# Attention by pairs of heads, with the row index innermost

## The chip, the cores and the metric

The kernel runs on one core of a Trainium2 chip. The metric is the time of one execution on the device, in microseconds.

## What is computed

A gated block: a causal long convolution in place of attention, then a mixture of experts. With x of 8 batches × 128 × 256, cut to what matters:

```python
# attention: k = v = ctx, q = layernorm(x); 16 heads of 8 rows, L = 256
kv  = einsum('bhil,bhjl->bijhl', k_, v_)             # products of the rows of a head
y   = causal_convolution(kv, ssm_kernel[h])           # along l, by head
out = y + kv * D[h]
out = einsum('bijhl,bhil->bjhl', out, q_)             # times q, summed over i
x = x + tanh(g_xattn) * out
# experts on layernorm(x): 32 experts, 4 for each token, capacity 128, and a shared expert
x = x + tanh(g_ffn) * (inp + experts + sigmoid(..) * shared)
```

`kv` is symmetric in its two rows i and j, so the kernel forms 48 of the 64 products of a head: low × low (16), low × high (16), high × high (16), where low are rows 0 to 3 and high rows 4 to 7.

## The kernel before

All work is written out by hand for each engine, with semaphores. The 8 batches go in two halves of four (g = 0, 1). A half has 16 heads, in four chunks (`hc`) of four.

Attention, for each head (a "unit" v = 0 to 31): the products `kv` of a chunk are formed by `product` (line 257) from `ctxT`, in three instructions of 512 elements for each partition; VectorE forms chunks 0 and 1 of the first half, GpSimd the other six (`pairs`). The Toeplitz weights `toep` of a head get the skip weight D on their diagonal: ScalarE makes the diagonals from `skip_sb` (line 400), GpSimd adds them (`add_skip`, line 284). TensorE's `unit` (lines 909 and 910) multiplies both, 48 × 8 = 384 and 192 columns, into one of four banks. VectorE's `unit_mul` reads the bank and multiplies by the queries `qT` into `prod` (lines 604 and 606: 128, 128 and 256 elements); `unit_sum` adds over the eight rows (line 614). For eight of the 32 heads GpSimd adds instead, in three halvings (`sum_unit`, lines 303 to 307). `prod` has three buffers, `kv` six.

In these tiles the index of the batch and sequence block (n, eight values) is innermost, so that the sum's index i is a step away from it: `prod` is written at a step of eight elements and read contiguously by the sum.

The engines' queues are in program order. GpSimd's order is a written list: the skips, the products by chunk, sums between them, then `low_part` (line 296, the low parts of the shared expert's weights in two-part form), `count_choices` and `scale_rows`. Between the units of the second half TensorE does the transposes of the first half's result (`out_T`, line 923), its normalised rows (`rows_T`, line 931), the router's `logits` and the first of the shared expert's products (`sh_gu(0)`, line 987). VectorE's part of the first half (`add_out`, `out_stats`, `norms`, `stage_lo`, `choose`, `sh_mul(0)`) stands between its units. When the last unit is summed, `out_T(2)` and `out_T(3)` transpose the second half's result; the rest of the routing, the shared expert, the 32 experts and the last additions follow.

SyncE issues the loads in a written order; the skip weights and a part of x are issued by ScalarE. A memory of zeros (`zeros`) is sent to `y_dram`, to which the experts' rows are later scattered.

Of the kernel before, what the change touches and what calls it, by code (L numbers as in the profile page):

```python
# [9 lines left out]
def build(nc, x, ctx, g_xattn, g_ffn, ker, skip, w_norm, w_router, w_gu, w_down, sw_gate, sw_up,  # L10
# [30 lines left out]
    with ExitStack() as es:  # L41
        sb = lambda name, shape, dt=F32: es.enter_context(nc.sbuf_tensor(name, shape, dt))
        sem = lambda name: es.enter_context(nc.semaphore(name))
        bank = [es.enter_context(nc.psum_tensor(f"bank{i}", [P, 512], F32)) for i in range(8)]
# [7 lines left out]
        zeros = sb("zeros", [P, D])  # L52
# [13 lines left out]
        kv = sb("kv", [P, KR, NE, QH * NC])  # L66
# [31 lines left out]
        with ExitStack() as first_use:  # L98
            early = lambda name, shape: first_use.enter_context(nc.sbuf_tensor(name, shape, F32))
            q_sb = early("q_sb", [P, B, L])  # L100
            ctxT = early("ctxT", [P, Q, HC, HD, QH * NC])
            qT = early("qT", [P, Q, P, NC])
            oT = early("oT", [P, Q, NC, P])
            prod = early("prod", [P, 3, HD, NC, HD])
# [5 lines left out]


        sgu_raw = wgu[:].rearrange("p r n c f -> p (r n c f)")[:, 0:4 * FS].rearrange("p (n c f) -> p n c f", n=2, c=2)
        toep_flat = toep[:].rearrange("p h l -> p (h l)")
        kv_flat = kv[:].rearrange("p k e n -> p (k e n)")
# [62 lines left out]
        on_pool = (8, 11, 14, 16, 19, 22, 25, 28)  # L177
        by_pool = lambda v: sum(u < v for u in on_pool)
        by_dve = lambda v: v - by_pool(v)
# [11 lines left out]
        def _(sp):  # L191
# [5 lines left out]
            for n in range(1, HC):  # L197
# [16 lines left out]
                         zeros[:].unsqueeze(1).broadcast_to((P, TOPK * B, D))).then_inc(y_zeroed, 16)  # L214
# [37 lines left out]
        def product(eng, g, hc, n, done):  # L252

            c = ctxT[:, g, hc]
            low, high = c[:, 0:LO], c[:, LO:HD]
            rows, cols = ((low, low), (low, high), (high, high))[n]
            eng.tensor_tensor(  # L257
                kv[:, (g * HC + hc) % KR, n * LO * LO:(n + 1) * LO * LO].rearrange("p (i j) n -> p i j n", i=LO),
                rows.unsqueeze(2).broadcast_to((P, LO, LO, QH * NC)),
                cols.unsqueeze(1).broadcast_to((P, LO, LO, QH * NC)), ALU.mult).then_inc(done, 1)  # L260

        @block.gpsimd
        def _(pool):
# [14 lines left out]
            nc.gpsimd.memset(zeros[:], 0.0).then_inc(pool_step, 1)  # L278
# [20 lines left out]
            def sum_unit(v):  # L299
                pool.wait_ge(unit_read, v + 1)  # L300
                g, h = divmod(v, UNITS)
                p = prod[:, v % 3]
                nc.gpsimd.tensor_tensor(p[:, :, :, 0:4], p[:, :, :, 0:4], p[:, :, :, 4:8], ALU.add).then_inc(halved, 1)
                pool.wait_ge(halved, 2 * by_pool(v) + 1)
                nc.gpsimd.tensor_tensor(p[:, :, :, 0:2], p[:, :, :, 0:2], p[:, :, :, 2:4], ALU.add).then_inc(halved, 1)
                pool.wait_ge(halved, 2 * by_pool(v) + 2)
                nc.gpsimd.tensor_tensor(oT[:, g, :, h * HD:(h + 1) * HD].rearrange("p n j -> p j n"), p[:, :, :, 0],
                                        p[:, :, :, 1], ALU.add).then_inc(oT_shared, 1)
# [46 lines left out]
            sum_unit(8)  # L355
            pairs(1, 1, (0, 1))
            sum_unit(11)
            pairs(1, 1, (2,))
            pairs(1, 2, (0,))
            sum_unit(14)  # L360
            pairs(1, 2, (1, 2))
            sum_unit(16)
            pairs(1, 3, (0, 1, 2))
            sum_unit(19)
            low_part(0)
            low_part(1)
            sum_unit(22)
            low_part(2)
            low_part(3)
            sum_unit(25)  # L370
            count_choices(0)
            sum_unit(28)
# [17 lines left out]
        def _(act):  # L390
            A = nc.scalar.activation
            act.dma_start(x_sb[:, GB:QB], x[:, GB:QB]).then_inc(in_x[1], 16)
            act.dma_start(skip_sb[:], skip).then_inc(in_skip, 16)
# [18 lines left out]
            def transposed_out(g):  # L412
                for lb in range(NB if g else 1):
                    act.wait_ge(t_in, NB * g + lb + 1)
                    A(qT[:, g, :, lb * QB:(lb + 1) * QB], PREP[NB * g + lb][:].rearrange("p (b n) -> p n b", b=QB),
                      ACT.Copy).then_inc(t_out, 1)
# [137 lines left out]
        def _(dve):  # L554
# [33 lines left out]
            def unit_mul(v):  # L588
                g, h = divmod(v, UNITS)
                dve.wait_ge(unit_done, v + 1)  # L590
# [5 lines left out]
                if v - 3 in on_pool:  # L596
                    dve.wait_ge(oT_shared, by_pool(v - 2))
                elif v >= 3:
                    dve.wait_ge(oT_ready, by_dve(v - 2))
                q = qT[:, g, h * HD:(h + 1) * HD]  # L600
                o = unit_bank(v)[:, 0:NE * NC].rearrange("p (i j n) -> p i j n", j=LO, n=NC)
                to = prod[:, v % 3]
                for n in range(2):
                    V.tensor_tensor(to[:, 0:LO, :, n * LO:(n + 1) * LO].rearrange("p j n i -> p j i n"), o[:, n * LO:(n + 1) * LO],  # L604
                                    q[:, n * LO:(n + 1) * LO].unsqueeze(1).broadcast_to((P, LO, LO, NC)), ALU.mult)
                V.tensor_tensor(to[:, LO:HD].rearrange("p j n i -> p j i n"), o[:, LO:].rearrange("p i j n -> p j i n"),  # L606
                                q.unsqueeze(1).broadcast_to((P, LO, HD, NC)), ALU.mult).then_inc(unit_read, 1)

            def unit_sum(v):
                if v in on_pool:  # L610
                    return
                g, h = divmod(v, UNITS)
                dve.wait_ge(unit_read, v + 1)
                V.tensor_reduce(oT[:, g, :, h * HD:(h + 1) * HD].rearrange("p n j -> p j n"),
                                prod[:, v % 3], AX.X, ALU.add).then_inc(oT_ready, 1)
# [154 lines left out]
            def transposed_out():  # L770
                dve.wait_ge(t_in, 2)
                V.tensor_copy(qT[:, 0, :, QB:2 * QB], PREP[1][:].rearrange("p (b n) -> p n b", b=QB)).then_inc(t_out_dve, 1)
# [11 lines left out]
            dve.wait_ge(in_ctx[1], 16)  # L784
            product(V, 0, 1, 0, kv0_ready)
            product(V, 0, 1, 1, kv0_ready)
            for v in range(LAST):
                g, n = divmod(v, UNITS)
                unit_mul(v)
                if v:  # L790
                    unit_sum(v - 1)
                if g == 0:
                    if n == 0:
                        product(V, 0, 1, 2, kv0_ready)
                    if n == 3:
                        q_stats(2)
                    if n == 4:
                        q_ask(1)
                    if n == 5:
                        q_scales(1)  # L800
                    if n == 6:
                        dve.wait_ge(tanh_ready, 1)
                else:
                    if n == 2:
                        add_out(0)
                    if n == 3:
                        out_stats(0)
                        add_out(1)
                    if n == 4:
                        out_stats(1)  # L810
                        out_ask(0)
                    if n == 5:
                        norms(0)
                    if n == 9:
                        stage_lo(0)
                    if n == 10:
                        choose(0)
                    if n == 14:
                        sh_mul(0)
            unit_sum(LAST - 1)  # L820
# [57 lines left out]
        def _(pe):  # L878
# [15 lines left out]
            def unit(v):  # L894
# [6 lines left out]
                if g == 0 and hc < 2:  # L901
                    pe.wait_ge(kv0_ready, 3 * (hc + 1))
                else:
                    pe.wait_ge(kv_ready, 3 * (g * HC + hc - 1))
                if v >= 4:
                    pe.wait_ge(unit_read, v - 3)
                o = unit_bank(v)[:, 0:NE * NC].rearrange("p (e n) -> p e n", n=NC)
                pairs = kv[:, (g * HC + hc) % KR, :, hh * NC:(hh + 1) * NC]
                T.matmul(o, toep[:, h, 0:P], pairs, start=True, stop=False)  # L909
                T.matmul(o[:, :, QB:NC], toep[:, h, P:2 * P], pairs[:, :, 0:QB], start=False, stop=True).then_inc(unit_done, 1)  # L910

            def out_T(p):
                pe.wait_ge(oT_ready, by_dve(UNITS * (p // 2 + 1)))
                pe.wait_ge(oT_shared, by_pool(UNITS * (p // 2 + 1)))
# [53 lines left out]
            def sh_gu(v, parts=(0, 1)):  # L968
# [6 lines left out]
                if v == 1:  # L975
                    pe.wait_ge(unit_read, LAST - 2)
# [14 lines left out]
            def sh_dn(v):  # L991
                i, m = v % CH, rows_of(v % CH)
                pe.wait_ge(sa_ready, v + 1)
                if v == 0:
                    pe.wait_ge(unit_read, LAST)
# [11 lines left out]
            for v in range(LAST):  # L1007
                g, n = divmod(v, UNITS)
                unit(v)
                if v == 11:  # L1010
                    prepare_T(1)
                if g:
                    if n == 5:
                        out_T(0)
                        out_T(1)
                    if n == 10:
                        rows_T(0)
                        rows_T(1)
                    if n == 11:
                        logits(0)  # L1020
                    if n == 13:
                        sh_gu(0)
# [127 lines left out]
```

## Time and profile before

| | us |
|---|---|
| median of 3 runs | 216.48 (216.4 to 220.5) |
| the profiled execution | 217.74 |
| its span | 215.7 |
| TensorE busy | 188.1 |
| VectorE busy | 130.9 |
| GpSimd busy | 123.3 |
| ScalarE busy | 81.2 |

The busy times are means over stages with different limits: attention ends at about 75 us, the routing and the shared expert's first half at about 102, the experts at about 184.

### The profile page before, as it was taken

The numbers are of one execution on the slowest core, as the hardware profiler recorded it, in microseconds if no ns is written. First come the engines' busy times: TensorE is split into PE (matmuls) and PEld (weight loads), VectorE is DVE, ScalarE is ACT, GpSimd is POOL, SyncE is SP. The second block draws the span as 40 slices with busy tenths as digits, with TensorE's granted clock in tenths as the row PEclk, the third lists the DMA queues.
The fourth block names the chain that finished last, engine by engine and source line by source line (L and its number), as shares of the span: only waits on it lengthen the run. The fifth ranks groups of instructions, "written<-read, shape, count | busy, mean of one in ns | idle before, by whom it ended". The sixth has DMA issues, their size and how long they took to land.

```text
span 215.7 us, 3022 instructions
## 1 busy us (share of the span) xinstructions
PE 188.1 (87%) x900; PEld 143.0 (66%) x900; DVE 130.9 (61%) x352; ACT 81.2 (38%) x190; POOL 123.3 (57%) x140
## 2 busy tenths in 40 slices
PE   0098699883899699999999999999999998999991
PEld 0074366551577588878777777777777775888860
DVE  0889999999979897963425322232322233038885
ACT  2560158000482628520346444434444442811110
POOL 3289909999665608117777777777777543300000
PEclk9999759999699999999999999999999999999996
DMA  5899999500059982203359999998943211199602
GB/s 126 319 397 379 262 325 384 199 5 0 0 174 289 296 267 81 100 0 97 97 127 319 307 323 316 310 300 307 308 155 111 85 42 48 67 301 350 228 0 97
DMA packets 21263, 42.59 MB, mean 197 GB/s; under 512 B 3078, under 2 KB 14283, under 8 KB 21248
## 3 DMA queue, kind: packets, MB, share of 16 engines
q1 hardware_dynamic: 17600, 34.05, 48.3%
q0 software_dynamic: 3072, 8.08, 11.8%
q10 hardware_dynamic: 576, 0.27, 0.6%
q8 instruction: 7, 0.11, 0.2%
q14 instruction: 8, 0.07, 0.1%
HBM read 32.22 MB, written 10.49 MB: 198 GB/s over the span
## 4 chain that ended last, share of the span: by engine, by line
PE 70%; DVE 9%; POOL 9%; ACT 4%; issue 4%; DMA 3%; ACTq 0%; DVEq 0%; POOLq 0%
PE bank L1066 18%; PE bank L1087 13%; PE bank L987 11%; PE bank L1000 8%; POOL kv L257 7%; PE bank L909 6%; PE bank L1054 4%; PE bank L1078 3%; DMA skip_sb<-in_L_xattn_D 3%; PE bank L910 3%; POOL toep L284 2%; PE bank L940 2%; DVE x_sb L858 1%; DVE stats L626 1%; DVE prod L604 1%
## 5 line engine op out<-in xcount | busy, mean ns | idle before, releaser
L343 POOL DMA_INDIRECT y_scratch<-toep,row_to x32 | 32.3, 1009 | 16.9 <-ACT toep L490 10.4
L338 POOL DMA_INDIRECT toep<-z_scratch,row_of x32 | 31.9, 997 | 15.3 <-issue 7.9
L909 PE MATMUL bank<-kv,toep 128*128 128x384 f32 x64 | 30.9, 568 | 9.2 <-DVE prod L606 7.8
L756 DVE TENSOR_TENSOR act_u<-act_g,bank 128x176 f32<-128x176 f32 x32 | 10.8, 338 | 41.0 <-ACT act_g L484 41.0
L1066 PE MATMUL bank<-wgu,xeT 128*128 128x352 f32 x80 | 27.0, 460 | 0.0
L1000 PE MATMUL bank<-sdn,sa 128*128 128x256 f32 (+1 forms) x96 | 22.7, 381 | 0.0
L257 POOL TENSOR_TENSOR kv<-ctxT 128x512 f32<-128x512 f32 x18 | 22.6, 1284 | 0.1
L1087 PE MATMUL bank<-wdn,toep 88*128 88x256 f32 x80 | 20.8, 381 | 1.0 <-DVE toep L762 1.0
L762 DVE COPY toep<-bank 88x256 f32<-88x256 f32 x32 | 13.5, 421 | 13.4 <-PE bank L1078 13.4
L987 PE MATMUL bank<-xs_hi,sgu_hi 128*128 128x512 f32 (+1 forms) x48 | 20.4, 424 | 0.3 <-DVE prod L606 0.3
L909 PEld LDWEIGHTS bank<-kv,toep 128*128 128x128 f32 x64 | 11.7, 216 | 13.5 <-issue 10.2
L606 DVE TENSOR_TENSOR prod<-bank,qT 128x256 f32<-128x256 f32 x32 | 20.4, 638 | 0.0
L490 ACT ACTIVATE toep<-bank 128x256 f32<-128x256 f32 x32 | 12.3, 384 | 21.5 <-PE bank L1087 17.2
L910 PEld LDWEIGHTS bank<-kv,toep 128*128 128x128 f32 x64 | 13.6, 213 | 10.2 <-issue 3.0
L604 DVE TENSOR_TENSOR prod<-bank,qT 128x128 f32<-128x128 f32 x64 | 20.2, 397 | 0.1
L1000 PEld LDWEIGHTS bank<-sdn,sa 128*128 128x128 f32 (+1 forms) x96 | 17.8, 189 | 3.1 <-issue 0.3
L1087 PEld LDWEIGHTS bank<-wdn,toep 88*128 88x128 f32 x80 | 14.9, 189 | 6.5 <-DVE toep L762 1.5
L484 ACT ACTIVATE act_g<-bank 128x176 f32<-128x176 f32 x32 | 10.2, 318 | 23.7 <-PE bank L1066 23.5
L987 PE MATMUL bank<-xs_hi,sgu_lo 128*128 128x512 f32 (+1 forms) x48 | 18.8, 391 | 0.0
L987 PE MATMUL bank<-xs_lo,sgu_hi 128*128 128x512 f32 (+1 forms) x48 | 18.7, 390 | 0.0
L910 PE MATMUL bank<-kv,toep 128*128 128x192 f32 x64 | 17.4, 357 | 0.0
L1066 PEld LDWEIGHTS bank<-wgu,xeT 128*128 128x128 f32 x80 | 13.8, 193 | 4.2
(121 smaller groups left out, 326.8 us busy)
## 6 DMA issues: line engine op xcount, KB each, us to landing
wgu<-in_w_gate_up SPq DMA_DIRECT2D x10, 704.0 KB
kv<-in_w_gate_up SPq DMA_DIRECT2D x6, 704.0 KB
y_scratch<-zeros SPq DMA_DIRECT2D x1, 4096.0 KB, 25.7
kv<-y_scratch SPq DMA_DIRECT2D x8, 512.0 KB, 7.4
wdn<-in_L_ffn_w_down SPq DMA_DIRECT2D x10, 352.0 KB
kv<-in_L_ffn_w_down SPq DMA_DIRECT2D x6, 352.0 KB
toep<-in_L_xattn_ssm_kernel SPq DMA_DIRECT2D x3, 512.0 KB, 8.2
z_scratch<-z SPq DMA_DIRECT2D x2, 512.0 KB, 5.5
```

The lines of the kernel that those rows point to most:

```text
L257: eng.tensor_tensor(kv[:, (g * HC + hc) % KR, n * LO * LO:(n + 1) * LO * LO].rearrange("p (i j) n -> p i j n", i=LO), rows.unsqueeze(2).br ...
L338: nc.gpsimd.indirect_dma_start(xe[:, e % RX], None, z_dram, bass.IndirectOffsetOnAxis(ap=row_of[:, e:e + 1], axis=0)).then_inc(in_xe[e % R ...
L343: nc.gpsimd.indirect_dma_start(y_dram, bass.IndirectOffsetOnAxis(ap=row_to[:, e:e + 1], axis=0), ye[:, e % RY], None, bounds_check=TOPK * ...
L604: V.tensor_tensor(to[:, 0:LO, :, n * LO:(n + 1) * LO].rearrange("p j n i -> p j i n"), o[:, n * LO:(n + 1) * LO], q[:, n * LO:(n + 1) * LO ...
L606: V.tensor_tensor(to[:, LO:HD].rearrange("p j n i -> p j i n"), o[:, LO:].rearrange("p i j n -> p j i n"), q.unsqueeze(1).broadcast_to((P, ...
L762: V.tensor_copy(aT[:, e % 2].rearrange("p c t -> p (c t)"), bank[4 + e % 2][0:HALF, 0:2 * P]).then_inc(at_ready, 1)
L909: T.matmul(o, toep[:, h, 0:P], pairs, start=True, stop=False)
L910: T.matmul(o[:, :, QB:NC], toep[:, h, P:2 * P], pairs[:, :, 0:QB], start=False, stop=True).then_inc(unit_done, 1)
L987: last = T.matmul(to[v % 2][0:m], sgu[w][:, n, c, i * P:i * P + m], xs[a][:, c], start=(c == 0 and k == 0), stop=(c == 1 and k == 2))
L1000: last = T.matmul(B_ACC[j // 2][:, (j % 2) * D:(j % 2 + 1) * D], sa[0:m, v % 2, j * P:(j + 1) * P], sdn[0:m, i], start=(i == 0 and j % 2 = ...
L1066: last = T.matmul(bank[u][:, 0:2 * F].rearrange("p (n f) -> p n f", n=2), xeT[:, u, c], slot_gu(e // 2 % SLOTS)[:, u, :, c], start=(c == 0 ...
L1087: last = T.matmul(bank[7][:, 0:D], aT[:, e % 2, c], slot_dn(e // 2 % SLOTS)[:, e % 2, c], start=(c == 0), stop=(c == 1))
```

## The change

The tiles get the row indices innermost: `kv` is (entry of batch and block, 48 products), `ctxT` and `qT` have the eight rows innermost, `prod` is (pair, batch and block, j, i) for two heads at once, and i, the index of the sum, is innermost. The products of a chunk are still three instructions of 512 elements, in runs of four or eight.

A "unit" of VectorE and GpSimd is now a pair of heads (w = 0 to 15). VectorE's `units_mul` reads two neighbouring banks and takes four instructions (256, 128, 128 and 512 elements) where two heads took six; `units_sum` adds 1024 elements. GpSimd sums six of the 16 pairs (4, 6, 8, 10, 12, 14) where it summed eight of 32 heads. TensorE's matmuls keep their sizes; two banks are freed at a time.

Chunk 1 of the first half is formed by GpSimd, no longer by VectorE. The skip weights' load is ScalarE's first. `zeros` is a part of `xnT`, and so `rows_T_out` waits until the zeros have been sent. The steps between the heads move to the nearest pairs; `sh_gu(0)` is cut in two, its second half behind the last pair.

```diff
-        on_pool = (8, 11, 14, 16, 19, 22, 25, 28)
+        PAIRS = LAST // 2
+        on_pool = (4, 6, 8, 10, 12, 14)
         def product(eng, g, hc, n, done):
             c = ctxT[:, g, hc]
-            low, high = c[:, 0:LO], c[:, LO:HD]
-            rows, cols = ((low, low), (low, high), (high, high))[n]
+            if n == 0:
+                rows, cols, J, I = c[:, :, 0:LO], c[:, :, 0:LO], LO, LO
+            else:
+                rows, cols, J, I = c[:, :, LO + 2 * n - 2:LO + 2 * n], c, 2, HD
             eng.tensor_tensor(
-                kv[:, (g * HC + hc) % KR, n * LO * LO:(n + 1) * LO * LO].rearrange("p (i j) n -> p i j n", i=LO),
-                rows.unsqueeze(2).broadcast_to((P, LO, LO, QH * NC)),
-                cols.unsqueeze(1).broadcast_to((P, LO, LO, QH * NC)), ALU.mult).then_inc(done, 1)
+                kv[:, (g * HC + hc) % KR, :, n * LO * LO:(n + 1) * LO * LO].rearrange("p x (j i) -> p x j i", j=J),
+                rows.unsqueeze(3).broadcast_to((P, QH * NC, J, I)),
+                cols.unsqueeze(2).broadcast_to((P, QH * NC, J, I)), ALU.mult).then_inc(done, 1)
...
             add_skip(0)
             add_skip(1)
-            add_skip(2)
-            for hc in range(2, HC):
+            for hc in range(1, HC):
                 pairs(0, hc, (0, 1, 2))
                 add_skip(hc + 1)
...
+            act.dma_start(skip_sb[:], skip).then_inc(in_skip, 16)
             act.dma_start(x_sb[:, GB:QB], x[:, GB:QB]).then_inc(in_x[1], 16)
-            act.dma_start(skip_sb[:], skip).then_inc(in_skip, 16)
...
             def rows_T_out(g, n):
                 act.wait_ge(xnT_out, p + 1)
+                act.wait_ge(y_zeroed, 16)
...
+            def units_mul(w):
+                g, h = divmod(2 * w, UNITS)
+                dve.wait_ge(unit_done, 2 * w + 2)
...
+                V.tensor_tensor(to[:, :, :, 0:LO, 0:LO], o[:, :, :, 0:cut].rearrange("p u n (j i) -> p u n j i", j=LO),
+                                q[:, :, :, 0:LO].unsqueeze(3).broadcast_to((P, 2, NC, LO, LO)), ALU.mult)
+                for u in range(2):
+                    V.tensor_tensor(to[:, u, :, 0:LO, LO:HD], high[:, u, :, :, 0:LO].rearrange("p n j i -> p n i j"),
+                                    q[:, u, :, LO:HD].unsqueeze(2).broadcast_to((P, NC, LO, LO)), ALU.mult)
+                V.tensor_tensor(to[:, :, :, LO:HD], high, q.unsqueeze(3).broadcast_to((P, 2, NC, LO, HD)),
+                                ALU.mult).then_inc(unit_read, 1)
...
+                V.tensor_reduce(oT[:, g, :, h * HD:(h + 2) * HD].rearrange("p n (u j) -> p u n j", u=2),
+                                prod[:, w % 3], AX.X, ALU.add).then_inc(oT_ready, 1)
```

GpSimd's list behind the skips is now:

```python
pairs(1, 0, (0, 1, 2)); sum_units(4); pairs(1, 1, (0, 1, 2)); sum_units(6)
pairs(1, 2, (0, 1, 2)); pairs(1, 3, (0,)); sum_units(8); pairs(1, 3, (1, 2))
low_part(0); sum_units(10); low_part(1); low_part(2); low_part(3); sum_units(12)
count_choices(0); sum_units(14); scale_rows(0)
```

## Rows read from the trace of the kernel before

**Rows 1.** Stretches: length, then busy us (instructions) of each engine, clock, DMA

```profile
75.00:84.00 9.00, 8.84 (x47) 7.50 (x45) 8.29 (x22) 4.48 (x10) 2.24 (x2) 1.00 0.74 228
84.00:102.50 18.50, 18.50 (x143) 14.87 (x141) 11.41 (x34) 6.50 (x16) 8.46 (x9) 1.00 0.18 58
```

**Rows 2.** The chain that ended last: start us, us, what

```profile
1.17 5.65 DMA skip_sb<-in_L_xattn_D
...
64.55 2.73 PE bank L987 x12
67.28 0.65 PE bank L909 x2
67.93 0.33 PE bank L910 x2
...
69.80 1.28 ACT L472
71.09 0.61 ACT kv L472
...
74.57 0.67 PE bank L923 x4
```

**Rows 3.** Groups by line and form, 0 to 75 us: busy us, mean ns, idle before

```profile
L909 PE MATMUL bank<-kv,toep 128*128 128x384 f32 x64 | 30.9, 568 | 9.2 <-DVE prod L606 7.8 <-POOL kv L257 0.9 <-DVE kv L257 0.5
L257 POOL TENSOR_TENSOR kv<-ctxT 128x512 f32<-128x512 f32 x18 | 22.6, 1284 | 0.1
L606 DVE TENSOR_TENSOR prod<-bank,qT 128x256 f32<-128x256 f32 x32 | 20.4, 638 | 0.0
...
L296 POOL TENSOR_TENSOR sgu_lo<-wgu,sgu_hi 128x704 fp32r<-128x704 f32 x4 | 6.6, 1682 | 0.0
L303 POOL TENSOR_TENSOR prod<-prod 128x256 f32<-128x256 f32 x8 | 5.8, 729 | 7.9 <-DVE prod L606 7.9
...
L307 POOL TENSOR_TENSOR oT<-prod 128x64 f32<-128x64 f32 x8 | 3.3, 416 | 0.6
...
L772 DVE COPY qT<-bank 128x512 f32<-128x512 f32 x1 | 0.7, 692 | 0.9 <-PE bank L890 0.9
```

**Rows 4.** The page's slices (5.39 us each): granted TensorE clock and DMA share, in tenths

```profile
PEclk9999759999699999999999999999999999999996
DMA  5899999500059982203359999998943211199602
```

**Rows 5.** The timeline of VectorE: start us, us, instruction

```profile
17.61 0.61 DVE L604 TENSOR_TENSOR prod<-bank,qT 128x128 f32<-128x128 f32 x2
...
18.07 0.63 DVE L606 TENSOR_TENSOR prod<-bank,qT 128x256 f32<-128x256 f32 x1
...
18.53 0.66 DVE L614 TENSOR_REDUCE oT<-prod 128x64 f32<-128x512 f32 x1
...
19.11 0.62 DVE L604 TENSOR_TENSOR prod<-bank,qT 128x128 f32<-128x128 f32 x2
...
22.10 1.40 DVE L570 BATCH_NORM_STATS2 stats<-x_sb 128x6 f32<-128x256 f32 x4
...
71.72 0.69 DVE L741 TENSOR_TENSOR sa<-kv,bank 128x512 f32<-128x512 f32 x1 [0.48 <-ACT kv L472]
...
72.33 0.63 DVE L604 TENSOR_TENSOR prod<-bank,qT 128x128 f32<-128x128 f32 x2
```

**Rows 6.** The page's costliest groups: a product of VectorE with a bank

```profile
L756 DVE TENSOR_TENSOR act_u<-act_g,bank 128x176 f32<-128x176 f32 x32 | 10.8, 338 | 41.0 <-ACT act_g L484 41.0
```

**Rows 7.** The timeline of GpSimd

```profile
12.63 4.51 POOL L257 TENSOR_TENSOR kv<-ctxT 128x512 f32<-128x512 f32 x3
...
22.37 1.26 POOL L284 TENSOR_TENSOR toep<-toep,kv 128x512 f32<-128x512 f32 x1
```

**Rows 8.** The timeline of SyncE's queue: the issue of chunks 1 to 3

```profile
2.60 0.43 SPq L196 DMA_DIRECT2D ctxT<-in_ctx  x1
```

**Rows 9.** DMA issues: KB, us from issue to landing

```profile
ctxT<-in_ctx SPq DMA_DIRECT2D x1, 384.0 KB, 7.4
```

More of the change, by code:

```diff
@@ L43, in build @@
         sem = lambda name: es.enter_context(nc.semaphore(name))
-        bank = [es.enter_context(nc.psum_tensor(f"bank{i}", [P, 512], F32)) for i in range(8)]
+        banks = es.enter_context(nc.psum_tensor("banks", [P, 8, 512], F32))
+        bank = [banks[:, i] for i in range(8)]
         ident = sb("ident", [P, P])
@@ L175, in build @@
         B_ACC = (bank[4], bank[5])
-        on_pool = (8, 11, 14, 16, 19, 22, 25, 28)
-        by_pool = lambda v: sum(u < v for u in on_pool)
-        by_dve = lambda v: v - by_pool(v)
+        PAIRS = LAST // 2
+        on_pool = (4, 6, 8, 10, 12, 14)
+        by_pool = lambda w: sum(u < w for u in on_pool)
+        by_dve = lambda w: w - by_pool(w)
         block = es.enter_context(nc.Block())
@@ L354, in _ @@
             pairs(1, 0, (0, 1, 2))
[L355 to L364, printed above, removed]
+            sum_units(4)
+            pairs(1, 1, (0, 1, 2))
+            sum_units(6)
+            pairs(1, 2, (0, 1, 2))
+            pairs(1, 3, (0,))
+            sum_units(8)
+            pairs(1, 3, (1, 2))
             low_part(0)
+            sum_units(10)
             low_part(1)
-            sum_unit(22)
             low_part(2)
             low_part(3)
-            sum_unit(25)
+            sum_units(12)
             count_choices(0)
-            sum_unit(28)
+            sum_units(14)
             scale_rows(0)
@@ L595, in unit_mul @@
                     dve.wait_ge(t_out_dve, 1)
[L596 to L605, printed above, removed]
@@ L611, in unit_sum @@
                     return
[L612 to L615, printed above, removed]
+                g, h = divmod(2 * w, UNITS)
+                dve.wait_ge(unit_read, w + 1)
+                V.tensor_reduce(oT[:, g, :, h * HD:(h + 2) * HD].rearrange("p n (u j) -> p u n j", u=2),
+                                prod[:, w % 3], AX.X, ALU.add).then_inc(oT_ready, 1)
@@ L783, in _ @@
             transposed_out()
[L784 to L791, printed above, removed]
+            for w in range(PAIRS):
+                g, k = divmod(w, PAIRS // Q)
+                units_mul(w)
+                if g and k == 3:
+                    norms(0)
+                if w:
+                    units_sum(w - 1)
                 if g == 0:
-                    if n == 0:
-                        product(V, 0, 1, 2, kv0_ready)
-                    if n == 3:
+                    if k == 1:
                         q_stats(2)
-                    if n == 4:
                         q_ask(1)
-                    if n == 5:
+                    if k == 2:
                         q_scales(1)
-                    if n == 6:
+                    if k == 3:
                         dve.wait_ge(tanh_ready, 1)
                 else:
-                    if n == 2:
+                    if k == 1:
                         add_out(0)
-                    if n == 3:
                         out_stats(0)
                         add_out(1)
-                    if n == 4:
+                    if k == 2:
                         out_stats(1)
                         out_ask(0)
-                    if n == 5:
-                        norms(0)
-                    if n == 9:
+                    if k == 5:
                         stage_lo(0)
-                    if n == 10:
                         choose(0)
-                    if n == 14:
+                    if k == 7:
                         sh_mul(0)
-            unit_sum(LAST - 1)
+            units_sum(PAIRS - 1)
             sh_mul(1)
@@ L1006, in _ @@
             prepare_T(0)
[L1007 to L1010, printed above, removed]
+            for w in range(PAIRS):
+                g, k = divmod(w, PAIRS // Q)
+                unit(2 * w)
+                unit(2 * w + 1)
+                if w == 5:
                     prepare_T(1)
                 if g:
-                    if n == 5:
+                    if k == 1:
                         out_T(0)
                         out_T(1)
-                    if n == 10:
+                    if k == 5:
                         rows_T(0)
                         rows_T(1)
-                    if n == 11:
                         logits(0)
-                    if n == 13:
-                        sh_gu(0)
+                    if k == 6:
+                        sh_gu(0, (0,))
+            sh_gu(0, (1,))
             ranks(0)
```

87 lines of the change are left out of this document (47 added, 40 removed).

## The prediction, made before the changed kernel was run

> **What bounds the kernel now.** I read the busy time by stretch first, then the chain, the groups of the attention stage, the clock by slice and single instructions. From 75 us on TensorE is busy in 8.84 of 9.00 and 18.50 of 18.50 us [rows 1], so that everything behind the transposes of the second half's sums (`out_T(2)`, at 74.57 us [rows 2]) follows them at a fixed distance. The question is when `out_T(2)` can start. In front of it TensorE is not the limit: the first matmuls of its heads stood idle for 9.2 us, 7.8 of them until VectorE had read a bank [rows 3], and the granted clock falls in three slices (0.7, 0.5, 0.6) where it waited [rows 4]. VectorE is the limit. One head costs it three products and a sum: 17.61 to 18.53 us for the products, 0.92 us, and 0.58 us for the sum [rows 5]; a pair of heads takes 1.84 and 1.16. GpSimd has room: it stood 7.9 us ahead of its sums, waiting for VectorE [rows 3].
>
> **VectorE's products.** The old product of 256 elements lasts 638 ns [rows 3], whereas 176 contiguous ones from PSUM last 338 [rows 6] and 512 last 690 [rows 5]; these two give 1.05 ns for an element, so 256 contiguous ones should last about 422. What sets the old products apart is that they write every eighth element of `prod`. From start to start the contiguous 512 take 0.61 us (71.72 to 72.33 [rows 5]), which is 0.54 for the elements and 0.07 fixed. The new four of a pair (256, 128, 128, 512 elements, all writing runs of four or more) then take 0.34 + 0.20 + 0.20 + 0.61 = 1.35 us, 0.49 less than now, 7.8 us over 16 pairs. No row has this form, so the bounds are 1.84 (nothing gained) and 1.07 (elements alone); I take 1.35, by the row with a PSUM operand, an SBUF operand and a contiguous result.
>
> The two products of 128 read PSUM at a step of eight elements. The nearest row is the copy into `qT`, which reads at a step of 128 and takes 692 ns for 512 elements [rows 3], as the contiguous product does. The Trainium skill (Advanced Engine Details and Errata, section PSUM Cachelines) says that PSUM has lines of 8 bytes and that patterns without two neighbours in a row slow matmuls; the copy shows nothing like it for VectorE. If that held for VectorE too, the two would cost some 0.2 us more a pair, which is hidden below.
>
> The Trainium skill also gives a fixed cost for each VectorE instruction that reads PSUM (VectorE: DVE Perf Modes, section on the TRN2 errata): 120 cycles beside one for each element, at 0.96 GHz. By it, as an estimate, the old six products take 1.82 us, which agrees with the 1.84 of the rows, and the new four 1.57; but for 512 elements it gives 0.66 where the row has 0.61 [rows 5].
>
> **VectorE's sums and chunk products.** A sum of 1024 elements is two of 0.58 less one fixed part, 1.12 us. VectorE now has 10 pairs of them (11.2 us) for 24 heads (13.9 us). The three products of chunk 1 leave VectorE, 2 to 4 us. All in all it is freed of some 13 us, and stops being the limit.
>
> **GpSimd** takes the load: those three products, and the sums of six pairs for those of eight heads. A product costs (22.6 − 4.51) / 15 = 1.21 us undisturbed [rows 3, 7]. The first three, run beside VectorE's, took 4.51, so 0.9 us more [rows 7]. The new products have runs of four or eight and one operand repeated on the innermost index. The nearest row for short runs is the first halving: runs of four, 256 elements, 729 ns [rows 3], which would make 1.46 for 512 if it scaled; the other end, no penalty at all, is 1.21. I take 1.21: from 512 to 704 contiguous elements (1682 ns [rows 3]) an element costs 2.4 ns, and at that price 256 contiguous ones would last 0.60 and more, near the 0.73 of the short runs. A pair's sum has 512 elements at 1.21 to 1.46, 256 at 0.73 and 128 strided at 0.42 to 0.83 [rows 3]; with the waits between them I take 2.7 us.
>
> **The sum.** GpSimd can start chunk 1 when its input is there, 2.60 + 7.4 = 10.0 us [rows 8, 9]. From there to the last low part of the shared weights (`low_part(3)`, which TensorE's `sh_gu(0)` waits for) it has, in order and without a pause: 0.9 (beside VectorE's two products); 21 products, 25.4; three skips of four heads, 3 × 1.26 = 3.8 [rows 7]; the sums of pairs 4, 6, 8 and 10, 4 × 2.7 = 10.8; four low parts, 6.7 [rows 3]; and 0.9 more where VectorE's `stage_lo(0)` (two SBUF operands) falls beside a low part, priced by the 0.9 above. That makes 48.5, so 58.5 us.
>
> Behind it TensorE runs the gate half of `sh_gu(0)`, 1.37 (half of 2.73), pair 15, 2 × 0.98, the up half, 1.37 [rows 2], and the ranks, 0.35 with the hand-over: 63.6. On ScalarE follow the copy of the ranks (0.3 with hand-over), the table load, 1.28, and the first SiLU, 0.61 [rows 2]: 65.8. VectorE's `sh_mul(0)`, 0.61 [rows 5], now stands in front of the last pair's sum, 1.12, and with 0.2 for hand-overs `out_T(2)` starts at 67.7. That is 6.8 us ahead of 74.57 [rows 2].
>
> **What lies beside that path.** GpSimd reaches its first sum (pair 4) at 10.0 + 0.9 + 12 × 1.21 + 3.8 = 29.2 us. VectorE has read pair 4 by about 15.3 (the first two heads, as now) + 5 × 1.35 + 3 × 1.12 + 1.4 for the statistics of the second half [rows 5] and an estimated 1.5 for their small steps = 28.3. So 0.9 us is in hand; the later sums have 2 and more. While VectorE does those statistics, now all in one pair's turn, TensorE has no bank to write and idles for some 2 us; I expect the lower clock level there, as the slices show now [rows 4], so that one pair takes up to 3.9 us instead of 1.96; this uses up the margin. Banks come free by pairs, which costs nothing as long as TensorE has 1.96 us for a pair and VectorE about 2.5.
>
> The skip weights land 5.65 us after their issue at 1.17 [rows 2]; issued first they let ScalarE and thus the queries start up to 0.9 us earlier. The group of x behind them on that queue is issued some 0.45 us later. I count both at nothing, as GpSimd waits for its chunk until 10.0 anyway; without that cover they are worth up to 0.9 either way. `rows_T_out` gets a wait for the zero fill of `y_dram`; ScalarE's queue stands behind it and, through `xnT`, the logits. The DMA line is idle from slice 8 on, 43 us [rows 4], and `xnT` is written near 52, so it costs nothing; a fill that ended later would cost its lateness. The matmuls keep their sizes.
>
> **Forecast.** The profiled execution took 217.74 us for a span of 215.7; 6.8 less gives 210.9. It lies 1.3 above the median of the runs shown, 216.48, so for the median I say 209.7.
>
> **Rivals.** First, VectorE's products stay at 1.84 (the step of the write was not what made them slow). Then pair 4 is read 5 × 0.49 = 2.5 us later, 0.9 of it covered, and the last two pairs add 1.0: 2.6 lost, gain 4.2, 212.3 us. For it speaks that 128 elements go from start to start in about 0.23 us, little over my 0.20; against it the 638 ns.
>
> Second, on the other side: GpSimd pays for short runs with a repeated operand. All 21 products lie on the path, so each tenth of a microsecond costs 2.1 us; the gain is gone at 1.21 + 6.8 / 21 = 1.53 us a product. If GpSimd slows as VectorE does by its step (638 against 422, a factor of 1.5), a product takes 1.8, and the kernel 12.4 − 6.8 = 5.6 us more than before, 222.1. At the 1.46 of the halving rate the gain is 1.5, 215.0. Against it: the halving in runs of four shows hardly any penalty.
>
> Third, the disturbances that I added (0.9 twice) don't occur and a pair's sum takes 2.5: 2.6 earlier, gain 9.4, 207.1.
>
> Fourth, the change doesn't shorten the stage at all, since the low clock and VectorE's statistics stall GpSimd's sums again and again: 216.5, with little for it in the rows, as the sums behind pair 4 have time in hand.
>
> **Chances.** The forecast with the third rival, gains from 4.4 to 10.5: 0.65. The first rival, the 215.0 case and the fourth, within 2%: 0.23. The second at its full price: 0.12. Two per cent, 4.3 us, is about what a measurement of this kernel tells from no change. The range takes in the third rival with a microsecond to spare, 206, and goes up to 217, past the first and the fourth; the second at full price is left out, and little below.
>
> **What would show it.** Right: VectorE's four products at 1.3 to 1.5 us a pair from start to start; GpSimd without a pause of over 1 us from 10 to 58 us; its products at 1.2 us; `out_T(2)` near 68 and the same distance from there to the end. Wrong: GpSimd products above 1.5 us; GpSimd standing ahead of its sums for VectorE; TensorE at the low clock over several pairs; a stretch behind `out_T(2)` that is no longer dense on TensorE, so that the earlier start is given back.

## The result, and the profile after

| | before | after |
|---|---|---|
| median, us | 217.61 (20 runs) | 216.58 (20 runs) |
| profiled execution | 217.74 | 216.16 |
| its span | 215.7 | 213.9 |
| `out_T(2)` starts | 74.57 [rows 2] | 72.17 |

The ratio of after to before is 0.992, 95% interval 0.9891 to 0.9948: a gain of 0.8%, 1.7 us, where the forecast was 6.8 us. Medians are over all executions; ratios leave out those more than 1.5% above their kernel's fastest, and two of the kernels below (GpSimd's wait alone, chunk 1 on VectorE) were profiled in such an execution, so that of their traces only the first 20 us are read. `out_T(2)` came 2.4 us earlier, not 6.8. Behind it nothing changed: from there to the end of the span it was 141.1 us and is 141.7, and TensorE is as dense as in [rows 1]. The windows of after (columns as in [rows 1]):

```profile
75.00:84.00 9.00, 8.85 (x52) 7.79 (x51) 7.14 (x20) 6.19 (x13) 4.45 (x4) 1.00 0.38 131
84.00:100.40 16.40, 16.40 (x126) 12.86 (x125) 10.65 (x33) 4.79 (x13) 6.29 (x7) 1.00 0.21 65
```

So the loss lies in front of `out_T(2)`. The groups of after from 0 to 75 us, to be read beside [rows 3]:

```profile
L911 PE MATMUL banks<-kv,toep 128*128 128x384 f32 x64 | 29.0, 537 | 7.0 <-DVE prod L615 5.8 <-DVE kv L262 1.2
L262 POOL TENSOR_TENSOR kv<-ctxT 128x512 f32<-128x512 f32 x21 | 21.8, 1064 | 0.1
...
L623 DVE TENSOR_REDUCE oT<-prod 128x128 f32<-128x1024 f32 x10 | 12.1, 1210 | 0.0
...
L615 DVE TENSOR_TENSOR prod<-banks,qT 128x512 f32<-128x512 f32 x16 | 10.9, 681 | 0.0
L613 DVE TENSOR_TENSOR prod<-banks,qT 128x128 f32<-128x128 f32 x32 | 7.6, 280 | 0.0
L309 POOL TENSOR_TENSOR prod<-prod 128x512 f32<-128x512 f32 x6 | 7.6, 1272 | 6.6 <-DVE prod L615 6.6
L610 DVE TENSOR_TENSOR prod<-banks,qT 128x256 f32<-128x256 f32 x16 | 6.7, 418 | 6.4 <-PE banks L912 6.4
```

The instructions are about as short as forecast, GpSimd's products shorter. What stayed is the waiting: TensorE's heads still wait 5.8 us for VectorE to read a bank (7.8 before), and GpSimd still 6.6 us ahead of its sums (7.9 before). The timeline of VectorE says when (start us, us, instruction, idle time before it):

```profile
7.38 0.75 DVE L574 BATCH_NORM_STATS2 stats<-x_sb 128x6 f32<-128x256 f32 x2 [1.71 <-DMA x_sb<-in_x]
...
10.12 2.14 DVE L776 TENSOR_SCALAR q_sb<-x_sb,rq,nbq 128x256 f32<-128x256 f32 x2
12.17 3.20 DVE L262 TENSOR_TENSOR kv<-ctxT 128x512 f32<-128x512 f32 x2
...
19.51 0.42 DVE L610 TENSOR_TENSOR prod<-banks,qT 128x256 f32<-128x256 f32 x1 [3.54 <-PE banks L912]
19.85 0.48 DVE L613 TENSOR_TENSOR prod<-banks,qT 128x128 f32<-128x128 f32 x2
20.25 0.68 DVE L615 TENSOR_TENSOR prod<-banks,qT 128x512 f32<-128x512 f32 x1
...
48.72 0.17 DVE L643 TENSOR_SCALAR rv_in<-mv 128x4 f32<-128x4 f32 x1
48.80 1.66 DVE L644 TENSOR_SCALAR rv_in<-mv 128x4 f32<-128x4 f32 x1
...
70.30 0.69 DVE L750 TENSOR_TENSOR sa<-kv,banks 128x512 f32<-128x512 f32 x1 [2.44 <-ACT kv L476]
70.91 1.21 DVE L623 TENSOR_REDUCE oT<-prod 128x128 f32<-128x1024 f32 x1
```

and that of GpSimd:

```profile
10.02 3.13 POOL L262 TENSOR_TENSOR kv<-ctxT 128x512 f32<-128x512 f32 x3
...
23.79 3.04 POOL L262 TENSOR_TENSOR kv<-ctxT 128x512 f32<-128x512 f32 x3
32.52 1.27 POOL L309 TENSOR_TENSOR prod<-prod 128x512 f32<-128x512 f32 x1 [5.69 <-DVE prod L615]
...
48.76 1.67 POOL L301 TENSOR_TENSOR sgu_lo<-wgu,sgu_hi 128x704 fp32r<-128x704 f32 x1
...
52.80 4.96 POOL L301 TENSOR_TENSOR sgu_lo<-wgu,sgu_hi 128x704 fp32r<-128x704 f32 x3
```

The start is late: VectorE's first product runs at 19.51, in the kernel before at 15.99. From 10 to 15 us VectorE and GpSimd slow each other. VectorE loses more: two steps of the queries take 2.14 us and two chunk products 3.20, beside the chunk-1 products that GpSimd now has at that time. In the kernel before they took 1.27 and 1.28:

```profile
9.00 1.27 DVE L767 TENSOR_SCALAR q_sb<-x_sb,rq,nbq 128x256 f32<-128x256 f32 x2
10.19 1.28 DVE L257 TENSOR_TENSOR kv<-ctxT 128x512 f32<-128x512 f32 x2
...
15.99 0.61 DVE L604 TENSOR_TENSOR prod<-bank,qT 128x128 f32<-128x128 f32 x2
```

GpSimd loses 1.0: 3.13, 1.71 and 3.48 us for three products, a skip and three products, which take 3.04, 1.26 and 3.04 later on. At 48.80 a step on four elements (for each partition) lasts 1.66 us, as long as GpSimd's low part beside it (48.76 to 50.43). The Trainium skill (SBUF — State Buffer, section Who interferes with whom) has a rule that fits: VectorE and GpSimd share a pair of ports, and in a two-port mode, which a `tensor_scalar` can enter, the one that comes second is blocked for the whole instruction of the other. The trace agrees: 1.66 us, against 0.17 for its twin ahead of it.

TensorE's timeline shows what this does there:

```profile
51.92 0.88 PE L911 MATMUL banks<-kv,toep 128*128 128x384 f32 x2 [3.11 <-DVE prod L615]
...
60.50 1.49 PE L911 MATMUL banks<-kv,toep 128*128 128x384 f32 x2
61.78 0.85 PE L912 MATMUL banks<-kv,toep 128*128 128x192 f32 x2
62.17 0.88 PE L989 MATMUL banks<-xs_hi,sgu_hi 128*128 128x512 f32 x1
...
72.17 1.09 PE L925 MATMUL banks<-ident,oT 128*128 128x128 f32 x8 [1.30 <-DVE oT L623]
```

It idles 3.11 us, as it waits for the pair of products behind that step; then the granted clock falls towards the lower level (1.2 GHz) in two slices of the page (0.7 and 0.6, from 53.5 to 64.2 us; in the kernel before it fell from 21.6 to 32.3 and from 53.9 to 59.3 [rows 4]); a head that takes 0.97 us at full clock takes 1.7 at 60.50. GpSimd had the last low part done at 57.76; TensorE comes to `sh_gu(0)`, which needs it, only at 62.17.

```profile
PEclk9999999999769999999999999999999999999999
```

At the end, the last pair's sum (70.91) stands on VectorE behind `sh_mul(0)`, which waits for a table load and a SiLU of ScalarE; TensorE idles 1.30 us for it.

### The profile page after: what moved, and what is told of

Same layout as the page of the kernel before. It is cut to its first block, busy times and chain, and to the rows that moved or that the text cites. A ratio compares the mean times of both kernels' runs of the same rounds, so it can differ in the third digit from the quotient of the medians.

```text
span 213.9 us, 2959 instructions
## 1 busy us (share of the span) xinstructions
PE 186.1 (87%) x900; PEld 143.0 (67%) x900; DVE 120.2 (56%) x303; ACT 81.2 (38%) x190; POOL 125.0 (58%) x137
## 4 chain that ended last, share of the span: by engine, by line
PE 61%; DVE 18%; DMA 6%; POOL 6%; issue 5%; ACT 3%; ACTq 0%; DVEq 0%; POOLq 0%
PE banks L1069 12%; PE banks L989 12%; PE banks L1090 9%; PE banks L1002 8%; PE banks L911 8%; PE banks L912 4%; DMA y_scratch<-toep,row_to 3%; POOL y_scratch L350 3%; DMA x_sb<-in_x 3%; PE banks L1057 2%; POOL toep L345 2%; PE banks L1081 2%; DVE oT L623 2%; DVE prod L615 2%; DVE kv L262 2%
## 5 line engine op out<-in xcount | busy, mean ns | idle before, releaser
L345 POOL DMA_INDIRECT toep<-z_scratch,row_of x32 | 31.9, 996 | 15.3 <-issue 9.4
L911 PE MATMUL banks<-kv,toep 128*128 128x384 f32 x64 | 29.0, 537 | 7.0 <-DVE prod L615 5.8
L1069 PE MATMUL banks<-wgu,xeT 128*128 128x352 f32 x80 | 27.0, 460 | 0.0
L1002 PE MATMUL banks<-sdn,sa 128*128 128x256 f32 (+1 forms) x96 | 22.7, 382 | 0.0
L1090 PE MATMUL banks<-wdn,toep 88*128 88x256 f32 x80 | 20.9, 383 | 1.2 <-DVE toep L771 1.0
L262 POOL TENSOR_TENSOR kv<-ctxT 128x512 f32<-128x512 f32 x21 | 21.8, 1064 | 0.1
L989 PE MATMUL banks<-xs_hi,sgu_hi 128*128 128x512 f32 (+1 forms) x48 | 20.9, 435 | 0.0
L1002 PEld LDWEIGHTS banks<-sdn,sa 128*128 128x128 f32 (+1 forms) x96 | 17.9, 190 | 3.1 <-issue 0.3
L912 PEld LDWEIGHTS banks<-kv,toep 128*128 128x128 f32 x64 | 13.4, 209 | 9.7 <-issue 2.3
L989 PE MATMUL banks<-xs_lo,sgu_hi 128*128 128x512 f32 (+1 forms) x48 | 19.0, 395 | 0.0
L989 PE MATMUL banks<-xs_hi,sgu_lo 128*128 128x512 f32 (+1 forms) x48 | 18.9, 394 | 0.0
L911 PEld LDWEIGHTS banks<-kv,toep 128*128 128x128 f32 x64 | 11.6, 203 | 8.8 <-issue 7.0
L912 PE MATMUL banks<-kv,toep 128*128 128x192 f32 x64 | 17.1, 352 | 0.0
```

Source lines behind the costliest of these rows:

```text
L262: eng.tensor_tensor(kv[:, (g * HC + hc) % KR, :, n * LO * LO:(n + 1) * LO * LO].rearrange("p x (j i) -> p x j i", j=J), rows.unsqueeze(3). ...
L345: nc.gpsimd.indirect_dma_start(xe[:, e % RX], None, z_dram, bass.IndirectOffsetOnAxis(ap=row_of[:, e:e + 1], axis=0)).then_inc(in_xe[e % R ...
L912: T.matmul(o[:, QB:NC], toep[:, h, P:2 * P], pairs[:, 0:QB], start=False, stop=True).then_inc(unit_done, 1)
L989: last = T.matmul(to[v % 2][0:m], sgu[w][:, n, c, i * P:i * P + m], xs[a][:, c], start=(c == 0 and k == 0), stop=(c == 1 and k == 2))
L1002: last = T.matmul(B_ACC[j // 2][:, (j % 2) * D:(j % 2 + 1) * D], sa[0:m, v % 2, j * P:(j + 1) * P], sdn[0:m, i], start=(i == 0 and j % 2 = ...
L1069: last = T.matmul(bank[u][:, 0:2 * F].rearrange("p (n f) -> p n f", n=2), xeT[:, u, c], slot_gu(e // 2 % SLOTS)[:, u, :, c], start=(c == 0 ...
```

## The experiments

Four questions: is the late start the cause; which of its two parts; does the step that waits out a GpSimd instruction cost more than its 1.5 us; and does the order of the last sum matter. Three edits of the changed kernel, in these words below: *start* (ScalarE loads x ahead of the skip weights as before, and GpSimd waits with chunk 1 until VectorE has chunk 0), *step* (GpSimd starts its first low part behind VectorE's step), *sum* (the last pair's sum ahead of `sh_mul(0)`). Each ratio is to the kernel before measured beside it; the runs were taken on several occasions, so ratios compare better than medians. The expectations call the theory under test A and its rivals by further letters, anew in each.

**The start: x first.**

```diff
-            act.dma_start(skip_sb[:], skip).then_inc(in_skip, 16)
             act.dma_start(x_sb[:, GB:QB], x[:, GB:QB]).then_inc(in_x[1], 16)
+            act.dma_start(skip_sb[:], skip).then_inc(in_skip, 16)
```

> The changed kernel with ScalarE's two loads in the old order, x before the skip weights. Theory A (the loop of pairs starts late, and that delay lasts to the end; 1.9 us of it come from x landing at 7.4 us where it landed at 5.4): x lands at 5.4, the first products with q start near 17.5 us in place of 19.5, GpSimd's wait ahead of its first sum falls from 5.7 to below 4.5, out_T(2) starts at 70.0 to 70.8 in place of 72.2, the time is 1.3 to 2 us below the changed kernel. Theory B (the start is covered; the second half's chain through norms, logits and the last sums sets the time): the first products start earlier all the same, out_T(2) moves by less than 0.7 us.

**The start: GpSimd waits.**

```diff
             add_skip(1)
+            pool.wait_ge(kv0_ready, 3)
             for hc in range(1, HC):
```

> The changed kernel with one wait more: GpSimd starts the products of chunk 1 only when VectorE has formed those of chunk 0. Theory A: VectorE's normalisation of q (2.14 us for two) falls to 1.3 and its two products from 3.20 to 1.3, TensorE's first head starts near 13.4 us in place of 15.5, out_T(2) 1.3 to 2.2 us earlier, although GpSimd's products start 2.5 us later, since it has 5.7 us of waiting ahead of its first sum. Theory B: out_T(2) moves by less than 0.7 us. A third outcome, out_T(2) later by 1 us or more, would say that GpSimd's list is the limit as forecast.

**Both (the edit *start*).**

> Both edits, x first and GpSimd's wait. Theory A: the two delays add, the first products start near 15.5 us, GpSimd's wait ahead of its first sum falls to about 3, out_T(2) starts at 68 to 69.5, and the time is 2.7 to 4 us below the changed kernel, ratio to the kernel before 0.973 to 0.98. Theory B: below 1 us of gain over the changed kernel.

**The order of the loads alone, in the kernel before** (skip weights ahead of x).

> The kernel before with one part of the change alone, the skip weights loaded ahead of x. Theory A: x lands near 7.3 us in place of 5.4, TensorE's first head starts 1 us later (13.2 in place of 12.15), VectorE, which is the limit there, starts its loop up to 1 us later, and the time is 0.3 to 1.2 us above the kernel before. Rival (the order of the two loads does nothing, x is late for another reason): x lands at 5.4 to 5.9, no change.

Measured, ratio to before with its interval, and VectorE's first product: x first 214.68 us, 0.9851 [0.9799, 0.9903], 17.32 us; GpSimd waits 213.81 us, 0.9783 [0.9696, 0.987], 17.38 us; both 214.12 us, 0.9806 [0.9749, 0.9862], 16.25 us; the kernel before with the skip weights first 220.37 us, 1.0127 [1.0046, 1.0209], 17.09 us (15.99). Each half gives 2.1 to 2.2 us at the first product, both together 3.3. With GpSimd waiting, VectorE's two steps of the queries take 0.73 us and its two products 1.29; with x first alone the products still take 2.97. The order of the loads costs something by itself in the kernel before: 1.1 us at the first product and in the profiled span (216.8 for 215.7). The ratio says 1.3%, more than the 0.3 to 1.2 us expected, and where more than 1.1 us should arise is not shown. The reason for the late x is in the DMA issues of after (KB, us from issue to landing):

```profile
x_sb<-in_x ACTq DMA_DIRECT2D x1, 256.0 KB, 6.2
...
skip_sb<-in_L_xattn_D ACTq DMA_DIRECT2D x1, 8.0 KB, 4.3
```

In the kernel before x takes 4.7 us from issue, the skip weights 5.65 [rows 2]; with the order changed there, x takes 6.2 as well. Ahead of x, the 8 KB cost it 0.45 us of issue and 1.5 of flight. Why so much, no run tells.

With both, VectorE's timeline is the one of before again (10.21 1.28 for the two chunk products), the first product 0.3 us late. Yet `out_T(2)` came at 70.41, not at the 68 to 69.5 expected (x first alone: 70.57, in its range): 3.3 us at the start became 1.8. So the start is a cause, but not the only one. The step on four elements still lasts 1.68 us there (46.54), and the windows of that kernel show the low clock still present, only earlier (after has 0.82, 0.83 and 0.66 from 50 to 65 us):

```profile
50.00:55.00 5.00, 4.46 (x16) 3.21 (x14) 4.53 (x13) 3.05 (x7) 4.92 (x5) 0.66 0.00 0
55.00:60.00 5.00, 4.36 (x21) 3.75 (x22) 2.81 (x14) 3.62 (x8) 3.75 (x4) 0.71 0.71 207
```

**Chunk 1 back on VectorE** (x first; `product` of chunk 1 called by VectorE as before, GpSimd from chunk 2).

> The changed kernel with x first, and chunk 1 of the first half formed by VectorE as in the kernel before (GpSimd does the skip of heads 4 to 7 right behind the first two). Theory A (GpSimd's work on chunk 1 beside VectorE's start is the cost of that part): VectorE's two products of chunk 0 take 1.3 us in place of 2.97 and TensorE's first head starts near 12.2, but VectorE's three products of chunk 1 put some 2 to 4 us on VectorE ahead of the loop, so that out_T(2) is 0 to 1.5 us later than with x first alone (70.6): the move of chunk 1 gained little or nothing by itself. Rival (the move is what gained): out_T(2) later by over 2 us, the time by over 1%.

213.16 us, 0.968 [0.9593, 0.9767], and VectorE's first product at 16.03. The interval overlaps that of both, but lies below that of x first, with which it shares all but chunk 1: 1.7% faster, where `out_T(2)` 0 to 1.5 us later was expected, or over 2 us by the rival. So giving chunk 1 to GpSimd gained nothing; without GpSimd's wait it looks like a loss. How large a loss stays open: the ratio rests on two executions, whose mean granted clock was 0.989 and 0.999 (x first: 0.969 to 0.983).

**The step, with the start mended.**

```diff
             pairs(1, 3, (1, 2))
+            pool.wait_ge(rv_ask, 2)
             low_part(0)
```

> Both edits of the start, and GpSimd starts its first low part only when VectorE has written both halves of the root's input, so that VectorE's small step there does not meet a GpSimd instruction that has just begun. Theory D (that step takes 1.66 us in place of 0.16 since it waits for GpSimd's instruction, and the norms of the first half, the router and all behind them wait with it): the step falls to 0.2, the normalised rows' transposes and the logits come 1.3 to 1.6 us earlier, out_T(2) 1 to 1.5 us earlier than 70.4. Rival (slow for another reason, or off the path): the step stays above 1 us, or out_T(2) moves by less than 0.4 us.

210.61 us, 0.9664 [0.9596, 0.9732]. The step takes 0.16 us, GpSimd waits 0.74, and from 50 us on the clock stays up. TensorE's timeline with the start alone mended:

```profile
49.69 1.07 PE L912 MATMUL banks<-kv,toep 128*128 128x384 f32 x2 [3.13 <-DVE prod L616]
...
53.11 1.35 PE L934 MATMUL banks<-ident,z 128*128 128x128 f32 x8
55.64 2.35 PE L943 MATMUL banks<-wr,xnT 128*128 128x33 f32 x16 [1.18 <-ACT xnT L443]
```

and with the step too:

```profile
47.46 0.88 PE L913 MATMUL banks<-kv,toep 128*128 128x384 f32 x2 [1.61 <-DVE prod L617]
...
49.48 1.20 PE L935 MATMUL banks<-ident,z 128*128 128x128 f32 x8
51.77 1.97 PE L944 MATMUL banks<-wr,xnT 128*128 128x33 f32 x16 [1.09 <-ACT xnT L444]
...
56.29 0.47 PE L991 MATMUL banks<-xs_hi,sgu_hi 128*128 128x512 f32 x1 [0.53 <-POOL sgu_lo L301]
```

and the windows of the latter:

```profile
50.00:55.00 5.00, 3.91 (x27) 3.32 (x27) 4.99 (x14) 3.85 (x9) 5.00 (x4) 1.00 0.01 2
55.00:60.00 5.00, 4.47 (x20) 3.25 (x19) 4.21 (x15) 1.02 (x3) 4.76 (x6) 1.00 0.57 179
```

`out_T(2)` moves from 70.41 to 65.62. Of these 4.8 us 0.7 are there at `out_T(0)` (39.54 and 38.84, ahead of the edit). At the first head behind the step 2.2 are (49.69 and 47.46), at the logits 3.9 (55.64 and 51.77). So the step itself is worth 1.5, and what follows in the two slow windows 2.6. There the same work lasts longer at the lower clock: two heads take 3.42 us (49.69 to 53.11) and with the clock up 2.02 (47.46 to 49.48). The medians move by 3.5, the ratios by 1.4%; 1 to 1.5 us were expected, for the step without the clock. And now `sh_gu(0)` waits 0.53 us for GpSimd's last low part: GpSimd sets the path, as forecast, though the edit itself delays it. Its three last low parts take 6.00 us here and 4.96 in after, as `stage_lo(0)` now falls beside one: the second disturbance of the forecast, put at 0.9.

**The sum, with the start mended**, and **all three edits**.

```diff
-                    if k == 7:
-                        sh_mul(0)
             units_sum(PAIRS - 1)
+            sh_mul(0)
```

> Both edits of the start (x first, GpSimd's wait), and VectorE sums the last pair ahead of the shared expert's first product, not behind it. Theory C (in the changed kernel the last sum stands in line behind ScalarE's table load and SiLU, which TensorE meets as 1.3 us of waiting ahead of out_T(2)): the last sum runs near 66.5 us in place of 69.1, out_T(2) starts as soon as sh_gu(1) ends, 1.2 to 1.4 us earlier than with both edits of the start alone (70.4), and the time falls by about that, 1.0 to 1.4 us. Rival: TensorE's own work between the router's logits and out_T(2) sets it and what is gained is waited for elsewhere, below 0.5 us.

> All four edits: x first, GpSimd's wait for chunk 0, the last sum first, and GpSimd's low part behind the root's input. If A, C and D add: out_T(2) at 67.5 to 68.2, that is where it was forecast for the changed kernel, and 0.962 to 0.972 of the kernel before. If one of them only uncovers the next wait: out_T(2) above 68.8.

**The step and the sum with the start as changed.**

> The changed kernel with one edit: GpSimd waits for VectorE's request for the second half's inverse norms (the step behind rv_in) before low_part(0); the loads, chunk 1 and the last sum stay as in the changed kernel. Theory A (the small VectorE step that waits out a GpSimd instruction, and the low clock that TensorE's idle time then brings, cost by themselves what they cost with the start mended): rv_in lasts 0.2 us or less instead of 1.66, the granted clock is 1.0 from 50 us on, out_T(2) starts near 67.4 (4.8 earlier than 72.17) and the time falls by 3.5 to 4.8 us against the changed kernel, to 212 to 213. Rival B (the late start of the first half is what holds this stage, the lock only fills time that would be waited anyway): out_T(2) stays within 1 us of 72.2 and the time near 216. Rival C (GpSimd is pushed back by the wait and becomes last): the low parts end later than now, sh_gu(0) waits for them, and out_T(2) comes after 72.2.

> The changed kernel with one edit: the sum of the last pair stands ahead of sh_mul(0) on VectorE. Theory A (the last sum waits for ScalarE's table load and SiLU behind sh_mul(0)): TensorE's idle time of 1.30 us ahead of out_T(2) goes, out_T(2) starts 1.3 to 3.3 us earlier than 72.17, the time falls to 213 to 215.3. Rival B (out_T(2) then meets the next wait at once, such as the shared weights' part of TensorE's order): out_T(2) is earlier by under 1 us and the time stays at 216 or above.

> The changed kernel with both of these edits and the start as it is in the changed kernel. Theory A (two separate waits behind the start, which add): out_T(2) starts at 65.5 to 67.5, the time 210 to 212, that is 2 to 4 us above the kernel that has the mended start too (208.2). Rival B (with the start not mended, the first half ends too late for either to show): 214 to 216. Rival C (the start's delay is absorbed once these two waits are gone): as fast as the kernel with the mended start, 208.2 within 1 us.

All of them side by side; the last three columns are starts in the profiled execution (before: 45.16, 64.25 and 74.57).

| edits | median us | ratio to before | `out_T(0)` | `sh_gu(0)` | `out_T(2)` |
|---|---|---|---|---|---|
| none (after) | 216.58 | 0.992 [0.9891, 0.9948] | 41.79 | 62.17 | 72.17 |
| start | 214.12 | 0.9806 [0.9749, 0.9862] | 39.54 | 61.02 | 70.41 |
| step | 214.13 | 0.9814 [0.9733, 0.9895] | 42.63 | 60.91 | 70.34 |
| sum | 215.8 | 0.9896 [0.9815, 0.9978] | 42.58 | 62.38 | 70.32 |
| start, step | 210.61 | 0.9664 [0.9596, 0.9732] | 38.84 | 56.29 | 65.62 |
| start, sum | 211.49 | 0.966 [0.9581, 0.9738] | 39.83 | 59.14 | 67.07 |
| step, sum | 212.57 | 0.9734 [0.9653, 0.9815] | 43.09 | 60.54 | 68.42 |
| all three | 208.24 | 0.9524 [0.9463, 0.9586] | 39.81 | 57.26 | 65.13 |

All three give 4.0% of before's time against after; each alone gives 1.1, 1.1 and 0.2. On top of the other two, start gives 2.1 (0.9734 to 0.9524) and step and sum 1.4 each. Beside the intervals a single difference is small, and that the three alone make 2.4 and together 4.0 is hardly more than they allow. The version with all three beats both kernels.

The three starts tell the edits apart. `out_T(0)` comes at 41.8 to 43.1 without the edit *start* and at 38.8 to 39.8 with it; the spread of 1.0 to 1.3 us is between kernels that are alike up to there, so a single trace places a start no better than that. From `out_T(0)` to `sh_gu(0)` it is 19.3 to 21.5 us without *step*, 18.3 with it alone, and 17.45 in each of the three kernels with it and another. From `sh_gu(0)` to `out_T(2)` it is 9.3 to 10.0 without *sum* and 7.9 in all four with it. So each edit shortens its own stretch, whatever the others do.

In the three kernels in which GpSimd releases `sh_gu(0)` (start and step; step and sum; all three) the granted clock is 1.0 from 50 us on. What decides whether the clock falls behind a given idle time stays open: step alone and step with sum both idle 1.61 us there, and only one falls.

Several expectations were off in size, in both directions. Sum with the start mended brought `out_T(2)` 3.3 us forward, not 1.2 to 1.4; 1.9 of them are there at `sh_gu(0)`, ahead of the edit. All three gave 0.9524 and 65.13, better than 0.962 and 67.5. Step with sum came at 212.57 and 68.42, not by 212 and 67.5. Step alone missed: its clock still falls to 0.76 from 55 to 60 us, and it gave 1.1% (2.3 us) where 3.5 to 4.8 us were expected. Sum alone brought `out_T(2)` 1.85 us forward, of the 1.3 to 3.3 expected, but the time by only 0.2% (0.5 us), less than expected.

## Why the prediction was wrong

**Right: the prices.** A pair's four products take 1.34 us from start to start (19.51 to 20.25, and 0.60 for the last) where 1.35 was forecast, so the first rival is out: 256 elements take 418 ns where they took 638. Both kernels read them in runs, and only the old one wrote at a step of eight, which points to the write; no run changes that step alone. The two products that read PSUM at a step of eight elements take 0.40 (19.85 to 20.25), with nothing on top. The price by the Trainium skill (VectorE: DVE Perf Modes, section on the TRN2 errata), 1.57 a pair, was too high here. The sum is 1.13 (54.18 to 55.31 in after's timeline; forecast 1.12, though two of 0.58 less the fixed 0.07 would make 1.09). The second rival is out too: GpSimd's products became cheaper, 1.01 us (3.04 for three), not dearer. The distance behind `out_T(2)` held within 0.6 us.

**Wrong: the start, counted as it was.** The step that failed first reads "the first two heads, as now", with "I count both at nothing" for the loads. It has pair 4 read at 28.3; it was read at 32.5. From the first product on, the working held as a total: 15.3 to 28.3 was forecast, 13.0 us, and 19.51 to 32.5 is the same. The idle time of TensorE that it expected behind the statistics came (2.10 us ahead of 27.39), the low clock behind it did not (1.00 from 20 to 50 us). The 4.2 us are all ahead of the first product: TensorE's first head starts at 15.52 for 12.15, and its first two heads take 4.0 us for 3.2. The cover named for the loads, that GpSimd waits for its chunk until 10.0, covers GpSimd and not VectorE, which computes the queries from x. And the 0.9 put down for chunk 1 beside VectorE's products was charged to GpSimd alone; GpSimd does pay 1.0, but in after VectorE pays 2.8 us (2.14 and 3.20 for 1.27 and 1.28). The 2 to 4 us that chunk 1 was to free on VectorE bought nothing in time: with chunk 1 back there the kernel is no slower (0.968, against 0.9806 with *start*).

**Wrong: GpSimd as the limit.** The sum gave GpSimd's last low part at 58.5; it was done at 57.76, in spite of a pause of 5.69 us, as the 21 products took 21.8 us where 26.3 were put down, the four sums 2.4 each for 2.7, and the second disturbance of 0.9 did not fall there. The path had gone elsewhere: TensorE needed the low part only at 62.17. This is the 3.7 us that the forecast lacks at this point; 0.8 more come behind it, from six matmuls that take 2.13 us (62.17 to 64.30) instead of 1.37. That VectorE's step would wait out a low part stood nowhere in the working, and the working allowed for the low clock in one pair of the first half, not for most of the time from 52 to 64 us. The kernel before has the same wait, 1.08 us on the first of the two twin steps, and the low clock behind it (0.6 from 53.9 to 59.3 us [rows 4]); I had not read that row:

```profile
51.36 1.08 DVE L634 TENSOR_SCALAR rv_in<-mv 128x4 f32<-128x4 f32 x1
```

**Half right: the last sum.** Its place behind `sh_mul(0)` was in the sum. That it could stand ahead was not considered. Once the rest is mended that is worth 1.5 us from `sh_gu(0)` to `out_T(2)` (9.33 and 7.87), and 1.4% by the ratios.

With start and step mended, the forecast's own chain appears: `sh_gu(0)` released by GpSimd, and 9.3 us from there to `out_T(2)` (56.29 to 65.62; forecast 9.2). So the forecast's chain exists, but the changed kernel never came to run on it: what failed was the working's assumption that nothing else would be later than GpSimd. The fourth rival had the time (216.5), but not its reason: GpSimd's sums stalled once, not again and again.

## What to carry to other kernels

When work moves to an engine that has room, walk every other engine to each point where the two meet, from the first load on: a load moved up a queue (here 1.9 us on the landing of x), or an engine that starts earlier (2.8 us on VectorE), can take its price from whoever shares the queue or runs beside it, even where nobody waits for the load itself. A margin of 0.9 us between two engines is no margin if the start of one is taken over unread. And look along the path for short steps of VectorE that meet a long instruction of GpSimd: the wait itself was 1.5 us here, and the low clock behind it 2.6.

## What the runs showed of the hardware that was not expected

GpSimd's products of 512 elements, with one operand repeated on the innermost index, take 1.01 us against 1.21 before, and a halving of 256 elements 0.61 in runs of two, against 0.73 in runs of four before [rows 3]: shorter runs did not slow it. Whether the repeated operand or the order of the runs does this was not separated. A load of 8 KB ahead of one of 256 KB on the same queue made the larger one land 1.9 us later, in the changed kernel and in the kernel before alike (6.2 us from issue to landing for 4.7).
